# Eleven layer norms applied by ScalarE instead of VectorE in a fused attention and expert kernel

### What does this kernel compute?

```python
def _layernorm(x, axis=-1, eps=1e-05):
    m = jnp.mean(x, axis=axis, keepdims=True)
    v = jnp.var(x, axis=axis, keepdims=True)
    return (x - m) / jnp.sqrt(v + eps)
...
x = _layernorm(x + attention_A(x))            # 32 sequences x 256 tokens x 128 channels
# inside the ffn: layernorm(x, w) = (x - mean) * rsqrt(var + eps) * w
x = x + attention_B(layernorm(x, ln1_w))      # causal
x = x + moe_mlp(layernorm(x, ln2_w))
x = _layernorm(x_before_ffn + x)
```

### Which lines change?

VectorE no longer writes the normed tiles at the four "z" of A, the four "z" of B and the "end" of the first three units. It makes shift = -mean x rstd, a value per token and tile (128x2), in one instruction. ScalarE waits for it at the same place of ORDER and makes z = rstd x src + shift with one activation for each of the two tiles. The last unit's "end" stays as it was on VectorE, and so does GpSimd's own copy of A's norm (x1).

```diff
+        shift = each("shift", [P, TILES])
...
+        shifted = {s: sem(f"shifted_{s}") for s in "ABM"}
...
# ScalarE
+                if step == "z" or (step == "end" and u < UNITS - 1):
+                    act.wait_ge(shifted[s], u + 1)
+                    src, k = {"A": (ya, 1), "B": (x2, 0), "M": (acc, 0)}[s]
+                    for i in range(TILES):
+                        last = act.activation(z[u][:, i, :], src[u][:, i, :], ACT.Identity, bias=shift[u][:, i:i + 1], scale=rstd[u][:, k, i:i + 1])
+                    last.then_inc(out_done if s == "M" else z_done[s], 1)
...
# VectorE
+            def shift_of(u, k):
+                return dve.scalar_tensor_tensor(shift[u][:, :], mv[u][:, :, 0], -1.0, rstd[u][:, k, :], ALU.mult, ALU.mult)
...
                 if step == "z":
                     dve.wait_ge(rstd_done[s], u + 1)
-                    normalised(z, ya if s == "A" else x2, u, 1 if s == "A" else 0).then_inc(z_done[s], 1)
+                    shift_of(u, 1 if s == "A" else 0).then_inc(shifted[s], 1)
...
                 if step == "end":
                     if u < UNITS - 1:
                         dve.wait_ge(rstd_done["M"], u + 1)
-                        normalised(z, acc, u, 0).then_inc(out_done, 1)
+                        shift_of(u, 0).then_inc(shifted["M"], 1)
```

### Where does the old version spend its time?

The page is one execution under the profiler, slowest core; times in us unless marked ns, Lnnn a source line. Parts: engine busy times, 40 slices in busy tenths (PEclk is TensorE's granted clock), DMA queues, the critical chain, the costliest instruction groups (busy, mean ns, idle before and its releaser), DMA issues.

```text
span 210.3 us, 4999 instructions; the slowest of 8 cores (204.3 to 210.3 us)
## 1 busy us (share of the span) xinstructions
PE 167.7 (80%) x1961; PEld 104.1 (49%) x1961; DVE 166.0 (79%) x321; ACT 115.8 (55%) x178; POOL 113.9 (54%) x157
## 2 busy tenths in 40 slices
PE   6852663799898989999989899999897697598900
PEld 4541321333443444545545435567686596388900
DVE  6683990896859998888988858784998997947894
ACT  3220111878746986668747638999970737373000
POOL 2379960743413031044824517787556799598962
PEclk9998555555579999999999969999999999679985
DMA  5622882332020121220312200000000000000002
GB/s 105 170 57 76 221 249 73 99 87 81 1 71 11 39 60 55 67 76 19 100 51 79 76 4 1 4 3 0 3 2 3 0 3 2 25 3 0 3 0 75
DMA packets 13225, 10.79 MB, mean 51 GB/s; under 512 B 2065, under 2 KB 11026, under 8 KB 13202
## 3 DMA queue, kind: packets, MB, share of 16 engines
q1 hardware_dynamic: 13202, 10.47, 18.0%
HBM read 6.73 MB, written 3.67 MB: 49 GB/s over the span
## 4 chain that ended last, share of the span: by engine, by line
PE 33%; DVE 23%; POOL 13%; ACT 10%; DMA 9%; issue 5%; SPq 4%; ACTq 0%; DVEq 0%; POOLq 0%
PE psum L674 10%; PE psum L559 7%; ACT pt L536 5%; PE psum L630 5%; POOL tmp L483 4%; DVE mx L829 4%; DVE z L751 4%; PE psum L634 3%; PE psum L658 3%; DMA scratchA1q<-qs 3%; DVE tmp L760 2%; ACT hid_f L551 2%; SPq L356 2%; DVE mx L832 2%; ACT hid L552 2%
## 5 line engine op out<-in xcount | busy, mean ns | idle before, releaser
L536 ACT ACTIVATE pt<-psum 128x1024 f32<-128x1024 f32 (+1 forms) x64 | 55.8, 915 | 20.2 <-PE psum L658 20.1
L829 DVE TENSOR_REDUCE mx<-psum 128x4 bf16<-128x1024 f32 x32 | 37.8, 1220 | 3.7 <-PE psum L630 3.3
L674 PE MATMUL psum<-pt,v 128*32 128x256 f32 (+1 forms) x512 | 35.4, 404 | 1.4 <-ACT pt L536 1.1
L832 DVE TENSOR_REDUCE mx<-psum 128x6 bf16<-128x768 f32 x32 | 29.6, 954 | 5.3 <-PE psum L634 5.2
L630 PE MATMUL psum<-kp,qp 24*128 24x256 f16 (+1 forms) x256 | 26.5, 301 | 8.3 <-DMA qp<-scratchA0q 5.4
L452 POOL TENSOR_SCALAR_AFFINE_SELECT pt<-pt 128x512 f32<-128x512 f32 x32 | 20.2, 639 | 21.2 <-ACT pt L536 20.5
L559 PE MATMUL psum<-xs,w1s 128*128 128x256 f16 x192 | 25.8, 291 | 6.1 <-DVE tmp L760 4.8
L463 POOL TENSOR_TENSOR rstd<-ve,halfc 128x2 f32<-128x2 f32 (+1 forms) x11 | 10.0, 906 | 33.1 <-DVE ve L852 30.0
L658 PE MATMUL psum<-qp,kp 25*128 25x256 f16 (+1 forms) x256 | 22.0, 287 | 6.5 <-DMA qp<-mt 6.0
L483 POOL TENSOR_TENSOR tmp<-tmp 128x512 f32<-128x512 f32 (+2 forms) x21 | 22.6, 1078 | 5.3 <-DVE tmp L760 3.9
L559 PEld LDWEIGHTS psum<-xs,w1s 128*128 128x128 f16 x192 | 19.2, 104 | 10.5 <-DVE tmp L760 5.4
(11 more groups left out here) (112 smaller groups left out, 256.8 us busy)
## 6 DMA issues: line engine op xcount, KB each, us to landing
hid_f<-in_w SPq DMA_DIRECT2D x2, 512.0 KB, 5.1
tmp<-in_w SPq DMA_DIRECT2D x2, 512.0 KB, 7.9
xin<-in_x SPq DMA_DIRECT2D x4, 128.0 KB, 4.1
out<-z SPq DMA_DIRECT2D x3, 128.0 KB, 1.9
ropes<-in_rope SPq DMA_DIRECT2D x1, 256.0 KB, 4.1
qp<-mt SPq DMA_DIRECT2D x16, 4.0 KB
pt<-in_w_a SPq DMA_DIRECT2D x1, 192.0 KB, 3.5
pt<-in_w_b SPq DMA_DIRECT2D x1, 192.0 KB, 2.9
```

The lines of the kernel that those rows point to most:

```text
L536: act.activation(pt[pt_at[at] % PT_SLOTS][:, :, 0:n], src, ACT.Exp, scale=SCALE).then_inc(a_free, 1)
L674: last = pe.matmul(ps[32 * j:32 * j + 32, start:T], v[u][:, kt, 2 * (J * (q // 2) + j) + q % 2, :], probs, start=kt == 0 and q % 2 == 0, s ...
L829: dve.tensor_reduce(mx[u][:, 1:3, heads], ps[:, :].rearrange("p (h t n) -> p t h n", t=TILES, h=2), AX.X, ALU.max).then_inc(d_free, 1)
L832: dve.tensor_reduce(mx[u][:, :, heads], blocks, AX.X, ALU.max).then_inc(d_free, 1)
```

### What were the times without the change?

| | |
|---|---|
| time, median of 2 runs | 214.77 us (214.53 to 215.01) |
| the profiled execution's own time | 212.07 us |
| its span (cores 204.3 to 210.3) | 210.3 us |
| PE busy | 167.7 us (80%) |
| DVE busy | 166.0 us (79%) |
| ACT busy | 115.8 us (55%) |
| POOL busy | 113.9 us (54%) |
| chain that ended last, by engine | PE 33%, DVE 23%, POOL 13%, ACT 10%, DMA 9% |
| z L751 in that chain | 4% |

### What was expected?

TensorE and VectorE, both 80 to 90% busy, bound the kernel until about 160 us, then M's chain through GpSimd and VectorE. Gains 0.5 + 1.5 + 1.5 - 1.0 = 2.5 us give 212.3 us, range 208.8 to 216.6.

### Faster or slower?

The edit cost 5.3% of the run time.

The changed kernel is slower: 224.14 us (median of 11 runs) against 213.08 us (median of 10 runs of the kernel before on the same chips), a ratio of 1.0528 with a 95% interval of 1.0456 to 1.0600. By the ratio that is 11 us. The prediction had 212.3 us.

The account below looks back on a forecast made before the run.

Parts of the forecast that it names:

- Relief of VectorE by 9 us: Whole kernel: 22 norm instructions, about 11.5 us, leave VectorE; 11 small ones, 2 us, come; only part on the chain.
- ScalarE's price of 6 us: Whole kernel: ScalarE takes on 22 activations of about 0.28 us, so 6 us on an engine 55% busy.
- A gain of 0.5 us in A and B: Most norms of A and B take 0.7 us beside a nearly full TensorE, so only 0.5 us is gained.
- A gain of 1.5 us at B's last norm: B's last norm: two activations, 0.6 us, replace 2.94 us; GpSimd's sums start about 1.5 us earlier.
- A gain of 1.5 us at the first output norm: First output norm, 2.40 us on VectorE: the next expert product's gating waits behind it; some 1.5 us come back.
- 1.0 us for ScalarE's waits: B's last norm and the one before: ScalarE waits in its list, a Gelu comes 4 us later; 1.0 us loss.
- The way to the other side: Where ScalarE is full, shift waits of 1 to 4 us pass whole to Gelus and rests; kernel ends near 217 us.

Follow-up runs that it names:

- work alone: Kernel before, all norms on VectorE; ScalarE adds two unused activations of a constant tile at the same eleven places, without waiting: 1.0163 of before, 3.5 us slower.
- waits alone: Kernel before, VectorE also makes the shift and still applies all norms; ScalarE only waits for it at the eleven places: 1.0113 of before, 2.4 us slower.

### Why was the prediction wrong?

**The main cause.** The change put a wait and 0.88 us of work in the middle of ScalarE's strictly ordered list. The exponentials and Gelus behind it came late, TensorE ran dry, and its clock then fell. The worst place is the norm of A's second unit. There ScalarE waited 0.60 us, worked 0.88 us, and TensorE's gap for the next exponential grew from 0.16 to 1.62 us. Behind it the granted clock fell to its lower level (0.50) on all eight cores, and the stretch to the next norm took 16.0 us instead of 12.2: an estimate from the cores of one run, whose clock stayed low for 3.4, 6.8 or 10.2 us and whose stretch took 14.6, 16.0 or 17.4 us, gives 0.9 of these 3.8 us to the gap and 2.9 us to the slower clock. Gaps of 0.87 and 0.92 us at this place, with the clock at 1.00, lengthened the stretch by 0.1 us. With this one norm alone on ScalarE the kernel was slower by 2.1% (1.2 to 3.1), or 4.5 us; with the other ten there and this one back on VectorE the loss fell from 5.3% to 2.4%. With all 22 activations kept but held until after ScalarE's next exponential or Gelu, it fell from 5.3% to 1.7%. So place, not amount of work, made most of the 11 us (7.5 of them, give or take some 3 us by the intervals).

On the clock, the Trainium skill, "TensorE: Matmul & The Clock Gate", section "HAM oscillation — how this bites in real kernels", describes just such a cycle: TensorE waits for its input, falls to half its clock, and starts the next piece slow. The traces agree on the cycle, with the clock at 0.50 behind the gap. They differ on its size: in that section's example TensorE waits some 3 to 5 us each time, and here a gap of 1.62 us was enough on all eight cores; the measurement decides.

**Relief of VectorE by 9 us.** This was overstated: its busy time fell by 5.8 us. The small instructions for the shift took 3.4 us in all (0.32 us each and not 0.2), where 2 us were set down. The norms that went had taken 11.9 us, so this alone would leave 8.5 us; the rest of VectorE's work grew by 2.7 us, above all the rests of the Gelus (12.9 to 14.8 us, medians over the cores). The relief also won little, since VectorE then waited longer for others: 17.6 us for ScalarE instead of 9.3, and 25.9 us for TensorE instead of 19.8 (slowest core of each kernel).

**ScalarE's price of 6 us.** The term was 22 activations at 0.28 us, from the copy of 128x128. That copy reads PSUM and has no scale or bias per token; this form took 0.487 us, and the 22 held ScalarE for 9.5 us. An estimate from the Trainium skill, "ScalarE: Activation LUTs", section "Rules for kernel authors" (about 0.3 us for an activation with a bias per partition, and 0.83 ns for each element), gives 0.41 us; the form here has a scale per token besides, and the trace has 0.487 us, which decides. The work alone, with no waits, made the kernel 1.6% (0.6 to 2.6) slower, 3.5 us, though ScalarE was only 55% busy. That share is an average: at A's second norm TensorE was waiting for exactly the next exponential, and its gap there grew from 0.16 to 0.92 us.

**A gain of 0.5 us in A and B.** The prediction counted this for the norms that stand beside a nearly full TensorE. It is the step that failed: it has the wrong sign and the largest error. A's four norms were taken for cheap because each held VectorE for only 0.7 us. I priced what left VectorE and never looked at what stood behind the norm in ScalarE's list. From A's first norm to B's first, three stretches grew by 0.6, 3.8 and 2.1 us, 6.5 us in all. They stayed as before when A's norms were left on VectorE.

**A gain of 1.5 us at B's last norm.** The prediction had the norm done sooner by two short activations, and GpSimd's sums of the expert products 1.5 us sooner for it. The norm was indeed early: VectorE was free for the gating sooner. But GpSimd's sums began 8.0 us behind the start of the rstd, where it had been 8.1 (166.13 to 174.09 us against 156.62 to 164.73). The Gelu held back at this place owes GpSimd a rest to compute, 2.13 us, which stands ahead of the sums in GpSimd's own list. From this norm to the next it took 0.3 us less, not 1.5.

**A gain of 1.5 us at the first output norm.** Here the gating of the next expert product was to come sooner on VectorE. VectorE began the gating 2.2 us sooner (1.6 us behind the start of the rstd instead of 3.8), as said. TensorE's next product began 3.7 us behind the start of the rstd instead of 5.1, but this won nothing, since TensorE had run dry earlier: ScalarE had waited 7.67 us at this place with a Gelu behind it, and TensorE stood 4.99 us for that Gelu, where before it had stood 3.21 us for the gating. From there to the end took 34.7 us instead of 33.5. About 0.5 us of this lies ahead of the next output norm. The rest is at the very end (4.1 us instead of 3.3 behind the last rstd), where ScalarE's four last activations end after VectorE's own norms; the prediction had no term for that.

**1.0 us for ScalarE's waits.** The prediction took this off for a Gelu held back at B's last norm and a smaller wait at the norm before it. The mechanism was right, but it was priced for these two norms alone and too low. From B's second norm to its last the kernel lost 2.8 us (1.3 us behind the second norm, for which nothing was set down, and 1.5 us behind the third); the waits without the work lost 1.7 us there. The way to the other side that I named, held Gelus passed on whole and 217 us, was the right kind, but it had neither the exponentials of A nor the clock. What I missed is that a wait placed in one engine's list is paid by everything behind it, and that TensorE pays for a gap again at half its clock.

**What stays open.** Behind the same gap the clock stayed low for 3.4 us on some cores and for up to 13.7 us on others. Mostly it stayed low longer where it fell later behind the gap (the figures stand in the last part), but why is not shown. The loss of 2.1 us from A's last norm to B's first belongs to A's norms; ScalarE waits 1.95 us at A's last norm there, and the clock fell in this stretch on four cores only (21.4 to 22.8 us, against 18.7 on the other four and 17.9 before). That norm wasn't tried alone. The waits alone cost 2.4 us and the work alone 3.5 us; the 5 us that the change costs beyond their sum are traced to the clock only in part, at A's second norm above all.

### What carries over to other kernels?

Before moving work to an engine that looks idle, find in the timeline what stands directly behind the new place in that engine's list and who waits for it; a wait there holds back all of it, and the engine's average share says nothing about this. If the input comes late, put the consumer one large instruction later: here that alone took the loss from 5.3% to 1.7% with the work unchanged. Where TensorE lives on a stream of small results, judge a gap by the granted clock of the microseconds behind it, on every core, and not by the gap's own length alone.

### What did the runs show of the hardware that was not expected?

- A gap of 1.62 us of TensorE was followed by a fall of the clock on all eight cores; gaps of 0.87 us (waits alone) and 0.92 us (work alone) at the same place were not, on any core. At another place of the kernel a gap of 1.2 us (work alone) was followed by a fall on four cores of eight. In one and the same run, that with A's second norm alone on ScalarE, the stretch that followed the gap took 14.6 us on three cores and 18.5 us on another.
- How long the clock stayed low went with how late it fell. Over the sixteen cores of the changed kernel and of the run with that one norm alone, it stayed low for 3.4 us where it fell 0.2 to 0.3 us behind the end of the gap (five cores), for 6.8 us at 0.7 to 0.8 us (four cores) and for 10.2 us at 1.4 to 1.8 us (six cores); one core is apart, with 13.7 us at 0.95 us.
- An activation of 128x128 floats from SBUF with scale and shift per token took 0.487 us on ScalarE; VectorE's form of the same norm took 0.34 us in the median case at the norms of A and M, 0.66 us at those of B, and up to 2.28 us. The two longest, 2.14 and 2.28 us, ended within 0.1 us of a GpSimd instruction of 2.12 us, on the rest of a Gelu, that ran beside them.
